# Turned keys copied in another write order, and gathered and rebuilt rows merged by predicated copies

## What was changed

`merge` takes a half of a tile (8 offsets, 1024 columns) in one `copy_predicated`, which writes the rebuilt row wherever the integer flag `fresh` isn't zero, and leaves the gathered row elsewhere. `fresh` is the count itself, no longer one minus it. `rebuild` lays its products in other banks, so that a half reads two whole banks side by side. The copies of the turned keys write four offsets innermost, instead of the 32 sequences.

```diff
-        final = sb("final", [NENT, BLOCK]); keep = sb("keep", [NENT, BLOCK])
+        final = sb("final", [NENT, BLOCK]); fresh = sb("fresh", [NENT, BLOCK], I32)
...
-            if kind == "v":
-                return copy(dst.rearrange("p b (j o) -> p b j o", o=BLOCK)[:, :, :, 4 * q:4 * q + 4], src.rearrange("p o j b -> p b j o"))
-            return copy(dst.rearrange("p b (j o) -> p o j b", o=BLOCK)[:, 4 * q:4 * q + 4], src)
+            return copy(dst.rearrange("p b (j o) -> p b j o", o=BLOCK)[:, :, :, 4 * q:4 * q + 4], src.rearrange("p o j b -> p b j o"))
...
-            v.tensor_scalar(keep[:, :], PB[0:NENT, 3, 160:160 + BLOCK], -1.0, 1.0, ALU.mult, ALU.add).then_inc(keep_ready, 1)
+            v.tensor_copy(fresh[:, :], PB[0:NENT, 3, 160:160 + BLOCK]).then_inc(keep_ready, 1)
...
-            def merge(dst, k, comp_done, merged):
-
-                dve.wait_ge(comp_done, k // 2 + 1)
-                for o in range(4 * k, 4 * k + 4):
-                    rows = dst[0:NENT, 2, P * o:P * o + P]
-                    n = o // 2
-                    ins = v.scalar_tensor_tensor(rows, rows, keep[:, o:o + 1], PB[0:NENT, 4 + n // 4 + 2 * (o % 2), P * (n % 4):P * (n % 4) + P],
-                                                 ALU.mult, ALU.add)
-                ins.then_inc(merged, 1)
+            def merge(dst, half, comp_done, merged):
+
+                dve.wait_ge(comp_done, half + 1)
+                rows = dst[0:NENT, 2, 1024 * half:1024 * half + 1024].rearrange("p (n o d) -> p n o d", n=4, o=2)
+                new = fresh[:, 8 * half:8 * half + 8].rearrange("p (n o) -> p n o", o=2).unsqueeze(3).broadcast_to([NENT, 4, 2, P])
+                v.copy_predicated(rows, new, PB[0:NENT, 4 + 2 * half:6 + 2 * half, :].rearrange("p o (n d) -> p n o d", n=4)).then_inc(merged, 2)
...
-                        ins = t.matmul(PB[0:NENT, 4 + n // 4 + 2 * o, at:at + P], seq[rows, n, :], kv[rows, n, cols],
+                        ins = t.matmul(PB[0:NENT, 4 + 2 * (n // 4) + o, at:at + P], seq[rows, n, :], kv[rows, n, cols],
```

More of the change, by code:

```diff
@@ L584, in _ @@
             dve.wait_ge(got_vg[2], 16)
-            for k in range(4):
-                merge(vg, k, comp_v_done, merged_v)
+            for half in range(2):
+                merge(vg, half, comp_v_done, merged_v)
             rope_tables(0)
             dve.wait_ge(got_kg[2], 16)
-            for k in range(4):
-                merge(kg, k, comp_k_done, merged_k)
+            for half in range(2):
+                merge(kg, half, comp_k_done, merged_k)
             halves = [slice(0, NTILE // 2), slice(NTILE // 2, NTILE)]
```

## The computation

```python
# x: (32, 32, 256); 32 sequences of 32 new tokens; H, G, HD = 8, 4, 32; BLOCK = 16; WINDOW = 128
q, k, v = x @ Wq.T, x @ Wk.T, x @ Wv.T            # split in heads
q, k = rope(rms(q)), rope(rms(k))                  # at pos = kv_lens + t
slot, off = pos // BLOCK, pos % BLOCK
blk = take_along_axis(block_tables, slot)
k_blocks = k_blocks.at[blk, :, off, :].set(k)      # the new keys and values
v_blocks = v_blocks.at[blk, :, off, :].set(v)      # go into the paged cache
k_all, v_all = k_blocks[block_tables], v_blocks[block_tables]
scores = q @ k_all * SCALE, allowed where pos - WINDOW < kpos <= pos
x = x + (softmax(scores) @ v_all) @ Wo.T
x = x + einsum('bct,bcd->bdt', x, weights[subjects]) + bias[subjects]
```

## Baseline

| | |
|---|---|
| time, median of 3 runs | 125.4 us (123.98 to 125.61) |
| profiled execution | 124.92 us, span 123.1 us |
| granted TensorE clock, mean | 0.97; 0.83 from 41.2 to 51.4 us |
| busy share TensorE / VectorE / ScalarE / GpSimd | 81% / 81% / 60% / 57% |
| GpSimd waits for the store of vg to land | 7.07 us, until 41.41 us |
| last copy of turned keys ends, first score product starts | 62.6 us, 62.77 us |

### One profiled run, no edit

How to read it: one execution, slowest core, us unless ns; L and a number is a source line. 1 busy time by engine, 2 the same in 40 slices (tenths; PEclk the granted TensorE clock), 3 DMA queues, 4 the chain that set the end, 5 groups by cost and what they waited for, 6 DMA issues and landing times.

```text
span 123.1 us, 3474 instructions
## 1 busy us (share of the span) xinstructions
PE 99.7 (81%) x1286; PEld 79.3 (64%) x1286; DVE 100.2 (81%) x347; ACT 73.5 (60%) x221; POOL 70.6 (57%) x107
## 2 busy tenths in 40 slices
PE   0029999999656599999763798999999999998861
PEld 0029988888545599999652566667676767675540
DVE  0599352799999999979969899999999999978421
ACT  1305736774456499917957667676767676767110
POOL 8347888899910588888401667644444444444400
PEclk9999999999999769999999779999999999999999
DMA  3979999998008744000000000000020002001111
GB/s 80 299 248 295 227 240 242 423 415 327 16 0 264 216 117 112 32 0 0 5 0 0 0 8 0 5 0 5 0 91 3 3 5 85 5 0 48 43 43 43
DMA packets 5744, 12.14 MB, mean 99 GB/s; under 512 B 1710, under 2 KB 4142, under 8 KB 4846
## 3 DMA queue, kind: packets, MB, share of 16 engines
q0 software_dynamic: 1376, 6.44, 16.7%
q1 hardware_dynamic: 3968, 4.95, 13.1%
q10 hardware_dynamic: 384, 0.53, 1.4%
HBM read 12.82 MB, written 2.62 MB: 125 GB/s over the span
## 4 chain that ended last, share of the span: by engine, by line
PE 43%; DVE 26%; ACT 8%; issue 8%; POOL 7%; DMA 5%; SPq 1%; POOLq 0%; ACTq 0%
POOL xboth L433 7%; PE PB L984 6%; PE PB L895 6%; DMA xn<-in_x 5%; PE PB L813 4%; DVE kg L652 4%; PE PB L949 3%; PE PB L919 3%; PE PB L953 3%; DVE kg L552 3%; DVE vg L552 3%; ACT kT L297 3%; PE PB L903 3%; PE PB L807 3%; PE PB L939 3%
## 5 line engine op out<-in xcount | busy, mean ns | idle before, releaser
L433 POOL TENSOR_TENSOR xboth<-xboth,rden 128x352 f32<-128x352 f32 x32 | 24.1, 775 | 28.5 <-DVE rden L658 28.5
L769 ACT ACTIVATE xboth<-kg,low 128x176 f32<-128x176 f32 x64 | 27.5, 431 | 14.9 <-DVE low L652 14.9
L652 DVE CUSTOM_DVE_ANT_0 kg<-PB,mask,rqS 128x176 f32<-128x176 f32 x64 | 21.4, 391 | 1.4 <-issue 1.2
L665 DVE COPY xboth<-PB 128x512 f32<-128x512 f32 x16 | 11.0, 690 | 3.3 <-PE PB L953 3.3
L949 PE MATMUL PB<-C,xboth 128*128 128x128 f32 x32 | 10.2, 320 | 3.5 <-POOL xboth L433 2.8
L637 DVE TENSOR_SCALAR mask<-C,lower 128x128 f32<-128x128 f32 x32 | 12.4, 430 | 0.0
L953 PE MATMUL PB<-C,xboth 128*128 128x128 f32 x64 | 12.2, 281 | 0.0
L769 ACT ACTIVATION_READ_ACCUMULATOR xboth<-kg,low 128x1 f32 x64 | 12.0, 187 | 0.0
L939 PE MATMUL PB<-kT,qT 32*64 32x176 f32 (+2 forms) x384 | 10.0, 290 | 1.2 <-ACT kT L297 1.2
L807 PE MATMUL PB<-qsw,xn 128*128 128x128 f32 x16 | 3.6, 423 | 8.6 <-DMA xn<-in_x 8.6
L382 POOL TENSOR_SCALAR mask<-C,upper 128x48 f32<-128x48 f32 x16 | 10.3, 670 | 0.1
(11 more groups left out here) (180 smaller groups left out, 250.8 us busy)
## 6 DMA issues: line engine op xcount, KB each, us to landing
xn<-in_x SPq DMA_DIRECT2D x2, 512.0 KB, 6.9
scratch_v<-vg SPq DMA_DIRECT2D x1, 768.0 KB, 4.3
scratch_k<-kg SPq DMA_DIRECT2D x2, 384.0 KB, 3.1
out<-xn SPq DMA_DIRECT2D x3, 256.0 KB, 2.2
wT<-in_w_qkvT SPq DMA_DIRECT2D x1, 512.0 KB, 8.0
C<-in_shape_const ACTq DMA_DIRECT2D x1, 440.0 KB, 5.4
woT<-in_w_oT SPq DMA_DIRECT2D x1, 256.0 KB, 9.0
out<-xn SPq DMA_DIRECT2D x2, 128.0 KB, 1.7
```

What stands on the lines that cost most here:

```text
L433: nc.gpsimd.tensor_tensor(pr, pr, rden[:, n, 2 * j:2 * j + 2].unsqueeze(2).broadcast_to([P, 2, NPOS]), ALU.mult).then_inc(normed, 1)
L652: v.tensor_tensor_reduce(masked[:, n % 3, g, :], PB[:, g, 0:NPOS], mask[:, n, P * (g % 2):P * (g % 2) + NPOS], rqS[:, n, g:g + 1], 3e38, A ...
L665: v.tensor_copy(pT[:, n % 2, 0:512], PB[:, 4, :]).then_inc(p_main_ready, 1)
L769: a.activation(prob[:, n % 3, g // 2, SECOND * (g % 2):SECOND * (g % 2) + NPOS], masked[:, n % 3, g, :], ACT.Exp, scale=-1.0, bias=low[:, ...
```

## Measured

Change in run time: -3.4%.

| | before | after |
|---|---|---|
| time, median of 4 runs | 125.42 us (123.98 to 125.61) | 121.15 us (120.32 to 122.96) |
| profiled execution | 124.92 us, span 123.1 us | 121.43 us, span 119.6 us |
| ratio, 95% interval | | 0.9661 (0.9556 to 0.9766) |

A forecast was written before the change was run, and what follows sets the result against it. VectorE's merges, then the turns (transposes and copies), were taken to bound the kernel where the change acts; 3.8 + 1.0 - 0.3 = 4.5 us gained gave 120.9 us, 8 times in 10 between 119.4 and 123.0.

The forecast's parts named there:

- The merges: VectorE's merges of vg and kg: two copies of 1024 columns per tensor, 1.9 us less twice, 3.8 us gained.
- The key copies of tile 2: In the first turned tile TensorE's transposes set the pace, so little comes of the faster copies of turned keys.
- The patches of vg: 0.3 us subtracted: the store of vg starts only 1.9 us earlier, the transposes needing its patch 3.8 us earlier.
- The keys of tiles 0 and 1: Between 56 and 62.4 us, four copies each of ScalarE and VectorE lie near the limit: 1.0 of 1.8 us gained.
- The loop over pairs: The main loop after the turned keys is left as it is, with no gain or loss counted.
- The strongest way to a slower kernel: Predicated copy needs two or more passes per column: no merge gain at 2.2 us, 127.5 us total at 3 us.

## Looking back

### Why the prediction held, and which of its terms did not

The main cause is VectorE's merges: with them alone changed the kernel stood 2.75 us under the kernel before, of 3.29 us for the whole change when it was measured again (on another chip). The kernel went from 125.42 to 121.15 us (and in the repeat from 124.81 to 121.52 us); 120.9 us was forecast, a gain of 4.5 us.

That the number came so close is in part luck. By the traces the change is worth 3.2 us. Two terms were wrong by 1.2 us (too low a gain) and 1.5 us (too low a loss) and nearly cancelled, two more were too high by 0.3 and 0.7 us, and the first pair of medians shows about 1 us more than the traces account for.

Tile 2 holds the blocks that the new tokens can write, tiles 0 and 1 the other gathered blocks; "turned" is transposed by TensorE and copied out of PSUM. The table has the stretches of the traces, in us, counted from the start of the vg merge. "TensorE filled" is the kernel before with 31 transposes that nobody reads, put where TensorE stands; "kg merge put back" is the whole change with kg merged by the 16 products; "patch of vg free" reads the patch of vg from the cache, so that it needn't wait for the store.

| kernel | kg transposes start | from there to the keys of tile 0 | from there to the first scores | sum |
|---|---|---|---|---|
| before | 9.21 | 13.76 | 7.76 | 30.73 |
| before, TensorE filled | 9.20 | 13.75 | 7.76 | 30.71 |
| key order alone | 9.21 | 14.97 | 7.01 | 31.19 |
| merges alone | 5.72 | 14.25 | 7.95 | 27.92 |
| kg merge put back | 7.44 | 12.56 | 7.37 | 27.37 |
| whole change | 5.73 | 14.33 | 7.47 | 27.53 |
| whole change again | 5.73 | 14.13 | 7.65 | 27.51 |
| whole change, patch of vg free | 5.76 | 12.50 | 7.85 | 26.11 |

- **The merges: right, a little too high.** The forecast priced a copy of 1024 columns at 1.15 us, under its nearest row, a product of 1024 columns at 1226 ns, and came to 3.8 us. 3.48 us came (9.21 less 5.73): a predicated copy of 96x1024 took 1286 ns in the mean on vg. The rows suggest that the saving lies in the smaller number of instructions and not in the predicate: a product with a sum over 128 columns took 263 ns (4.21 us for 16), so 1024 columns took 2.1 us in eight instructions, and one copy or one product of 1024 columns took 1.29 or 1.23 us. No run tests that.
- **The key copies of tile 2: this step failed.** The forecast said that TensorE's transposes set the pace there, so that little would come. ScalarE had more to do, already in the trace before: four key copies and then the tail copies, 9.1 us nearly back to back, where TensorE's transposes for them took 2.46 and 4.44 us.

```profile
41.83 2.88 ACT L297 COPY kT<-PB 128x384 f32<-128x384 f32 x4 [1.84 <-PE PB L895]
...
44.60 6.20 ACT L285 COPY v2t<-PB 48x256 f32<-48x256 f32 x17
```

With TensorE filled and its clock at 1.00 nothing was gained, as ScalarE still had its 2.94 and 6.24 us of copies. With the kg merge put back and the new copies (1.63 us for the four) the middle stretch fell from 13.76 to 12.56 us. So these copies are worth 1.2 us, as long as TensorE doesn't wait for a patch and doesn't run at a low clock.

- **The patches of vg: right in kind, wrong in size.** 0.3 us was forecast, 1.8 us is paid: with the patch freed from the store the middle stretch is 12.50 us, with it 14.33 us. The second tile of values is transposed 12.3 us after the end of the vg merge with the whole change (33.71 to 46.02 us), 12.1 us in the repeat, and 12.2 us with the merges alone and with the kg merge put back. That is one chain: store, patch of tile 0, patch of tile 1. The forecast set the 1.9 us by which the store starts earlier against the 3.8 us of the transposes and took off 0.3 us without a working; it left out the second patch, which is issued behind the first, and the 1.2 us of the key copies. An estimate from the rows gives the size: before the change the second tile had about 1.1 us to spare (its transposes start near 49.6 us, halfway through their 3.73 us from 47.77 us on, and 12.3 us after the end of the merge is 48.5 us). The store moved forward by 1.7 us, the transposes would have moved by 3.5 and 1.2 us, so 4.7 - 1.7 - 1.1 = 1.9 us are missing. By the Trainium skill, "DMA: Bandwidth & Descriptors", section "Anatomy of one DMA — SWDGE (gpsimd) path", a DMA issued on GpSimd's path costs about 2.0 us plus its bytes at 436 GB/s. The store of 768 KB is issued by SyncE; the same sum would give an estimate of 3.8 us for it, and the traces have 4.3 to 4.4 us from issue to landing.
- **The keys of tiles 0 and 1: too high.** 1.0 us was forecast, 0.3 and 0.1 us came in the two traces (7.76 to 7.47 and 7.65). The copies themselves are worth 0.43 us there. Up to the norms nothing is gained: VectorE's copies of v2 between the key copies wait for TensorE's transposes, with 0.4 us of idle time that it had not had, and the norms start at the same distance as before. And four small products of VectorE for the norms (`rqx`, 128x64) took 1.07 us before and 1.21 and 1.39 us after. In all eight traces this stretch less these four products is 6.69 to 6.70 us with the old write order and 6.25 to 6.27 us with the new one, and the rest of the difference is the length of the four, 0.74 to 1.59 us. They took 0.74 us in the one trace where GpSimd's products of 128x256 had ended before them (the key order alone), and more in the seven where one ran beside them, up to 722 ns for one that takes 241 ns otherwise. No run was made to test that as the cause.
- **The loop over pairs** takes 60.3 us before and 60.8 us after in the profiled executions, at granted clocks of 0.97 and 0.93, and 60.4 us at 0.97 when the change was profiled again. That is not put down to the change.

The account is 3.48 + 1.2 - 1.8 + 0.3 = 3.2 us to the first scores, and 30.73 less 27.53 is 3.20 us (the 0.3 us is the net of the last stretch: 0.43 us from the copies, 0.14 us lost in the four products). The repeated measurement has 3.29 us. The further 1 us of the first measurement's 4.27 us isn't put down to the change: its interval, 2.9 to 5.6 us, holds the 3.2 us, and in that pair of traces the vg merge already starts 0.81 us earlier, while across eight traces this start lies between 30.54 and 32.14 us with no order by kernel.

The new key copies are faster by themselves: 1045 to 587 ns on ScalarE, 1034 to 680 ns on VectorE, when the four adjacent words are written together and each word is no longer followed by one 704 bytes away (NPOS, 176 words). The same change turns the reads: PSUM is now read 512 bytes apart, where it was read in a row. No run takes the two apart. By the Trainium skill, "SBUF — State Buffer", section "Door 1: The DMA port swizzle (why `[64,N]` ≈ `[32,N]`)", accesses within one line of 16 bytes run at full bandwidth and each new line costs; the traces agree in direction, as four words fill such a line.

The strongest way to a slower kernel, a predicated copy that takes 2.2 or 3 us, did not happen: it took 1.29 us. Its price was mis-added, too: at 3 us each the merges would take 2 x (6 - 4.21) = 3.6 us more, not 3 us.

What stays open: what the new write order brings without the merges. It stood at 123.99 us against 124.0 us by its median, with one of four executions at 121.46 us. In its profiled execution, a long one, the granted clock was 0.50 and then 0.66 behind the pause of 2.27 us, TensorE set the pace, and 1.2 us were lost in the middle stretch (14.97 against 13.76 us). The other long executions may have lost it in the same way; no trace shows it. So part of what the key copies bring in the whole change may hang on the clock that the shorter merges kept at 1.00; the new write order with TensorE filled was not run. Equally, that the faster kg merge is worth nothing beside the rest of the change is shown to the first scores by the traces (27.37 us with it put back, 27.53 us without); the medians, 121.66 us with it put back against 121.25 us for the merges alone, don't separate them, and the whole change was not timed on that chip.

### What to carry to other kernels

Where a result feeds both a DMA chain and an engine's queue, shortening the work ahead of it moves the DMA chain by that gain only; further gains on the engines end in a wait for the last DMA of the chain, so count every transfer up to the one that is read. Add up the work of each engine in a stage where transposes and copies take turns, and don't stop at the engine whose row shows no idle time: TensorE, busy without a pause at a low granted clock, hid that ScalarE had more to do, and a faster TensorE brought nothing. One part of a change can be worth nothing while another path is as long, as the second merge was here; run the parts alone and with the wait taken out.

### What the runs showed of the hardware that was not expected

The granted clock of TensorE fell behind a pause of 2.27 us in two traces with the old merges (to 0.60 over the next 2.5 us, a mean of its levels of 2.4 and 1.2 GHz, and to 0.50, the lower level), and did not behind one of 2.23 us with only kg merged the old way. In the 8.1 us up to and with that pause TensorE had been busy for 5.16 us where the clock held, and for 3.73 of 8.3 us in the trace before, where it fell; no run tests what decides it. Keeping TensorE at work through the pause held the clock at 1.00, and brought no time (124.44 against 124.81 us).

A predicated copy with a flag repeated over 128 columns, in four dimensions and read from PSUM, cost little more per column than an f32 product of two inputs: 1.29 us for 1024 columns on 96 partitions, against 1.23 us for 1024 columns on 128.

Four products of VectorE on 128x64 took 0.74 us with GpSimd idle and 1.06 to 1.59 us with products of GpSimd running beside them, the same code in eight traces.
